# A five-layer graph network on one core: eight weight chunks of the first layer's second product split into fp32r parts, and the constant products between the steps taken out

**Profile.** The page is one execution under the profiler, slowest core; times in us unless marked ns, Lnnn a source line. Parts: engine busy times, 40 slices in busy tenths (PEclk is TensorE's granted clock), DMA queues, the critical chain, the costliest instruction groups (busy, mean ns, idle before and its releaser), DMA issues.

```text
span 439.4 us, 5594 instructions
## 1 busy us (share of the span) xinstructions
PE 414.5 (94%) x2082; PEld 324.6 (74%) x2082; DVE 262.1 (60%) x559; ACT 161.8 (37%) x232; POOL 16.2 (4%) x25
## 2 busy tenths in 40 slices
PE   6997999999999999999999999998999989988983
PEld 3574778877866766886699989995465679987952
DVE  3977796678343579874254451152685656468755
ACT  2133534424112324641178861101134227374411
POOL 1090000000000000000000000000000000000000
PEclk9998999999999999999999969999999999999999
DMA  8999999999986508999990004494999939400001
GB/s 289 372 400 401 399 395 392 380 388 357 358 283 229 215 1 311 375 401 369 402 344 1 1 0 145 145 312 160 280 344 341 396 119 324 179 1 1 0 0 37
DMA packets 40766, 108.15 MB, mean 246 GB/s; under 512 B 4266, under 2 KB 4887, under 8 KB 40484
## 3 DMA queue, kind: packets, MB, share of 16 engines
q1 hardware_dynamic: 40308, 107.78, 67.1%
q10 hardware_dynamic: 432, 0.02, 0.1%
HBM read 107.40 MB, written 0.39 MB: 245 GB/s over the span
## 4 chain that ended last, share of the span: by engine, by line
PE 63%; issue 20%; DVE 8%; DMA 3%; ACT 2%; SPq 2%; POOL 0%; POOLq 0%; DVEq 0%; ACTq 0%
PE AC L483 14%; PE HP L497 6%; PE HP L483 5%; PE AC L770 5%; DMA raw<-L_gnn_W_dram 3%; PE AC L619 3%; PE TP L592 3%; PE SB L896 2%; PE AC L850 2%; PE HP L880 2%; PE TP L880 2%; PE SB L483 2%; PE TP L841 2%; PE AC L759 2%; PE AC L497 1%
## 5 line engine op out<-in xcount | busy, mean ns | idle before, releaser
L1452 DVE TENSOR_TENSOR parts<-raw,parts 128x1152 fp32r<-128x1152 f32 x46 | 61.4, 1377 | 21.7 <-ACT parts L1101 21.3
L483 PE MATMUL AC<-raw,elT 128*128 128x384 f32 x216 | 74.3, 495 | 0.0
L497 PE MATMUL HP<-parts 128*128 128x384 f32 x306 | 58.2, 343 | 1.7 <-DVE parts L1452 1.4
L483 PEld LDWEIGHTS AC<-raw,elT 128*128 128x128 f32 x216 | 40.4, 194 | 25.2 <-issue 2.2
L497 PEld LDWEIGHTS HP<-parts 128*128 128x128 f32 x306 | 52.8, 188 | 4.2 <-DVE parts L1452 2.0
L1101 ACT ACTIVATE parts<-raw 128x1152 fp32r<-128x1152 f32 x46 | 51.1, 1157 | 7.1 <-PE HP L497 5.1
L483 PE MATMUL HP<-raw,xT 128*128 128x384 f32 (+1 forms) x108 | 41.8, 534 | 0.3 <-ACT xT L1090 0.3
L483 PEld LDWEIGHTS HP<-raw,xT 128*128 128x128 f32 x108 | 19.7, 190 | 16.2 <-issue 9.1
L1483 DVE CUSTOM_DVE_ANT_0 tmp<-Hs,G 128x768 f32<-128x768 f32 (+1 forms) x24 | 22.1, 923 | 13.4 <-ACT Hs L1139 12.8
L1159 ACT ACTIVATE tmp<-tmp 128x768 f32<-128x768 f32 (+1 forms) x12 | 9.3, 772 | 47.3 <-DVE tmp L1517 47.3
L1757 DVE TENSOR_TENSOR parts<-tmp,parts 128x768 fp32r<-128x768 f32 x16 | 15.3, 958 | 18.0 <-ACT parts L1292 18.0
(11 more groups left out here) (261 smaller groups left out, 647.5 us busy)
## 6 DMA issues: line engine op xcount, KB each, us to landing
raw<-L_gnn_W_dram SPq DMA_DIRECT2D x42, 1152.0 KB, 11.0
raw<-L_gnn_W_type_dram SPq DMA_DIRECT2D x12, 1152.0 KB, 6.6
raw<-L_gnn_W_dram SPq DMA_DIRECT2D x16, 768.0 KB, 6.1
raw<-L_gnn_msg_W_dram SPq DMA_DIRECT2D x6, 1152.0 KB, 16.3
raw<-L_gnn_agg_W_dram SPq DMA_DIRECT2D x4, 1152.0 KB, 11.2
G<-L_gnn_a_src_dram SPq DMA_DIRECT2D x7, 384.0 KB, 9.0
G<-L_gnn_a_dst_dram SPq DMA_DIRECT2D x7, 384.0 KB, 11.3
raw<-L_gnn_W_dram SPq DMA_DIRECT2D x6, 384.0 KB, 6.5
```

Of the source, the lines that this page charges most:

```text
L483: last = pe.matmul(o, left(kt), w[:, j, a:b], start=start and j == 0, stop=stop and j == k - 1)
L497: return pe.matmul(o, x[:, kt * P:(kt + 1) * P], w[:, j, :], start=start and first, stop=stop and final)
L1452: dve.tensor_tensor(lo_of(k), half_of(k), hi_of(k).bitcast(F32), ALU.subtract).then_inc(ev("lo_made"), 1)
```

**Timings so far.**

| | before |
|---|---|
| median of 3 runs | 439.05 us (438.9 to 439.92) |
| the profiled execution's own time | 441.67 us |
| its span | 439.4 us |
| mean granted TensorE clock | 0.987 |
| TensorE matmul busy | 414.5 us (94%) |
| VectorE busy | 262.1 us (60%) |
| ScalarE busy | 161.8 us (37%) |
| GpSimd busy | 16.2 us (4%) |
| HBM read | 107.40 MB, 245 GB/s over the span |

**Reference program.**

```python
...
        h = (x @ W).reshape(n, heads, out_ch)
        alpha_src = jnp.einsum('nhc,hc->nh', h, a_src)
        alpha_dst = jnp.einsum('nhc,hc->nh', h, a_dst)
        e = jax.nn.leaky_relu(alpha_src[src] + alpha_dst[dst], NEG_SLOPE)
...
        alpha = p / denom[dst]
        msg = h[src] * alpha[:, :, None]
        out = jax.ops.segment_sum(msg, dst, num_segments=n)
        return out.reshape(n, heads * out_ch) + b
...
        h = gat_conv(x, src, dst, W1, a_src1, a_dst1, b1, H1, D)
        h = jax.nn.elu(h)
        out = gat_conv(h, src, dst, W2, a_src2, a_dst2, b2, 1, D)
        return out
...
    x = _layernorm(x + _L0_gnn_ref(x, edge_index, L0_gnn_W1, L0_gnn_a_src1, L0_gnn_a_dst1, L0_gnn_b1, L0_gnn_W2, L0_gnn_a_src2, L0_gnn_a_dst2, L0_gnn_b2), axis=-1)
    x = _layernorm(x + _L1_gnn_ref(x, edge_index, edge_attr_32, node_type_6, ...), axis=-1)
    x = _layernorm(x + _L2_gnn_ref(x, edge_index, ...), axis=-1)
    x = _layernorm(x + _L3_gnn_ref(x, edge_index, edge_type_3, ...), axis=-1)
...
```

**Modification.** In the first layer, the first W2 chunk of heads 2 to 5 and both chunks of heads 6 and 7 (eight chunks, sixteen halves) are split as the W1 chunks are, with the ELU's output split too (`ehi`, `elo`). The order of ScalarE's and VectorE's steps in that layer is new; the bias is added by ScalarE (`z_out`, from PSUM) for heads 0 to 6, by VectorE for head 7 as before. The attention rows of heads 1 to 3 are loaded spread over the partitions, as those of the other heads are, and GpSimd's broadcasts are gone. One set of transposes (`turn_nodes(1)`) moves between the halves of a product, and in the last layer a few conversions and copies are placed elsewhere. Every call of `keep_busy`, 89 products in all, is removed.

```diff
...
+W2FIRST = 2
...
-        SPLIT += [(L0W1[i, a], h) for i in range(FIRST + 1, H0) for a in range(2) for h in range(2)]
+        for i in range(FIRST + 1, H0):
+            SPLIT += [(L0W1[i, a], h) for a in range(2) for h in range(2)]
+            if i - LAG >= W2FIRST:
+                SPLIT += [(L0W2[i - LAG, 0], h) for h in range(2)]
+        SPLIT += [(L0W2[H0 - 2, a], h) for a in range(2) for h in range(2)]
+        SPLIT += [(L0W2[H0 - 1, a], h) for h in range(2) for a in range(2)]
...
+        ehi = parts[:, 4 * CHUNK + 2 * D:4 * CHUNK + 3 * D]
+        elo = parts[:, 4 * CHUNK + 3 * D:4 * CHUNK + 4 * D]
...
-                for g in range(4, G0F + 1):
+                for g in range(3, G0F + 1):
...
-                if n in (2, 3, 4):
-                    load_arow(n - 1)
+                for g in (1, 2):
+                    if n == 3 * g + 2:
+                        load_arow(g)
...
-
-            def keep_busy(n, bank):
-                for _ in range(n):
-                    pe.matmul(bank[:, 0:P], ones[:, :], ident[:, :], start=True, stop=True)
...
+                if (n, 0) in SPLIT:
+                    for h in range(2):
+                        w2_half(g, a, h, n)
+                    return
...
+            def w2_half(g, a, h, n):
+
+                pe.wait_ge(ev("elu_lo"), elu_parts(g, a))
+                split_half(AC[:, h, 0:HALF], n, h, False, g == H0 - 1 and a == 1, ehi, elo)
...
-                keep_busy(5, SB[:, 1, :])
...
-                keep_busy(3, SB[:, 1, :])
...
-            w2(H0 - 2, 0, L0W2[H0 - 2, 0], False, False)
+            g = H0 - 2
+            w2_half(g, 0, 0, L0W2[g, 0])
             aggregate_T(H0 - 1)
-            w2(H0 - 2, 1, L0W2[H0 - 2, 1], False, False)
+            w2_half(g, 0, 1, L0W2[g, 0])
+            w2(g, 1, L0W2[g, 1], False, False)
...
+            g = H0 - 1
+            for h in range(2):
+
+                for a in range(2):
+                    w2_half(g, a, h, L0W2[g, a])
+                if h == 0:
+                    edge_transposes(2)
+                    edge_transposes(3)
...
-            keep_busy(2, SB[:, 0, :])
...
+                dense(halves(HP), left_h, L1M[a], range(3 * a, 3 * a + 3), a == 0, a == 1,
+                      between=(lambda: turn_nodes(1)) if a == 0 else None)
...
-            keep_busy(6, TP[:, 1, :])
...
-            keep_busy(28, SB[:, 0, :])
...
-            keep_busy(12, SB[:, 0, :])
...
-            keep_busy(2, SB[:, 1, :])
...
-            keep_busy(2, TP[:, 0, :])
...
-            keep_busy(12, TP[:, 0, :])
...
-            keep_busy(8, SB[:, 0, :])
...
-            keep_busy(2, SB[:, 1, :])
...
-            keep_busy(5, SB[:, 1, :])
...
-            keep_busy(2, AC[:, 1, :])
...
+            def z_out(g):
+
+                act.wait_ge(ev("summed"), g + 1)
+                act.wait_ge(ev("elu"), g)
+                for k in range(KT):
+                    c = g * KT + k
+                    ins = act.activation(tmp[:, 0, k * P:(k + 1) * P], block_of(TP, k), ACT.Identity, bias=biasT[:, c:c + 1])
+                ins.then_inc(ev("z"), 1)
...
+            def elu_hi(g, a):
+
+                act.wait_ge(ev("elu"), g + 1)
+                if g > W2FIRST:
+                    if a == 1 and g == H0 - 1 or a == 0:
+                        act.wait_ge(used, L0W2[g - 1, a] + 1)
+                act.activation(half(ehi, a), half(elbuf(g), a), ACT.Copy).then_inc(ev("elu_hi"), 1)
...
-                if g < H0 - 1:
-                    hi_chunk(L0W1[g + 1, 0])
+                if g - LAG >= W2FIRST:
+                    hi_chunk(L0W2[g - LAG, 0])
+                hi(L0W1[g + 1, 0], 0)
                 h_out(g, L0W1[g, 1])
-                if g < H0 - 1:
-                    hi_chunk(L0W1[g + 1, 1])
+                hi(L0W1[g + 1, 0], 1)
+                z_out(g - 1)
+                hi(L0W1[g + 1, 1], 0)
                 elu_exp(g - 1)
                 expo(g)
-            turned_out(H0 - 1)
-            elu_exp(H0 - 1)
+                hi(L0W1[g + 1, 1], 1)
+                if g - 1 >= W2FIRST:
+                    elu_hi(g - 1, 0)
...
+                if h == 0:
+                    for i in range(2):
+                        hi(L3W[2, 0, 0], i)
...
+            def zmin(g):
+                dve.wait_ge(ev("z"), g + 1)
+                done(dve.tensor_scalar(tmp[:, 1, :], tmp[:, 0, :], 0.0, None, ALU.min), "zmin")
+
+            def elu_lo(g, a):
+                dve.wait_ge(ev("elu_hi"), elu_parts(g, a))
+                dve.tensor_tensor(half(elo, a), half(elbuf(g), a), half(ehi, a).bitcast(F32), ALU.subtract).then_inc(ev("elu_lo"), 1)
...
-                    lo_chunk(L0W1[g + 1, 0])
+            for g in range(3, H0 - 1):
+                if g - LAG >= W2FIRST:
+                    lo_chunk(L0W2[g - LAG, 0])
+                lo(L0W1[g + 1, 0], 0)
                 dots(g)
-                if g < H0 - 1:
-                    lo_chunk(L0W1[g + 1, 1])
-                elu_in(g - 1)
+                lo(L0W1[g + 1, 0], 1)
                 scores(g)
+                zmin(g - 1)
+                lo(L0W1[g + 1, 1], 0)
+                weights(g)
+                lo(L0W1[g + 1, 1], 1)
                 elu_end(g - 1)
-                weights(g)
+                if g - 1 >= W2FIRST:
+                    elu_lo(g - 1, 0)
                 if g == 6:
                     dve.wait_ge(ev("ld_edge"), 16 * 5)
                     done(dve.tensor_scalar(eb2[:, :], eb2[:, :], -1.0, None, ALU.mult), "eb2_neg")
...
-            for g in SPREAD:
-                pool.wait_ge(ev(f"vrow{g}"), 32)
-
-                pool.wait_ge(ev("weights"), 1)
-                for j in range(2):
-                    pool.partition_broadcast(arow(g)[j], vrow(g)[j]).then_inc(ev("vectors"), 1)
-                pool.wait_ge(ev("vectors"), 2 * g)
...
```

More of the change, by code:

```diff
@@ L283, in arow @@
             return [G[:, 2 * (g % 3) + j, 0:width(g)] for j in range(2)]
-        SPREAD = (1, 2, 3)
         def loads_of(g):
[L289 to L294, removed]
+            return g // 3 + 1
         def hbuf(g):
@@ L329, in chunk_part, with elu_parts @@
         def chunk_part(n):
-            return 0 if n in [L1D["out_W", 0]] + [L0W1[i, 0] for i in range(H0)] + [L3W[y, r, 0] for y in (1, 2) for r in range(REL)] else 1
+            return 0 if n in [L1D["out_W", 0]] + [L0W2[i, 0] for i in range(H0)] + [L0W1[i, 0] for i in range(H0)] + [L3W[y, r, 0] for y in (1, 2) for r in range(REL)] else 1
+        def elu_parts(g, a):
+            if g < H0 - 2:
+                return g - W2FIRST + 1
+            return H0 - 2 - W2FIRST + 2 * (g - (H0 - 2)) + a + 1
         def first_halves(k):
@@ L363, in load_arow @@
             def load_arow(g):
[L364 to L367, removed]
                 if g < G0F:
@@ L461, in wait_chunk, with dense @@
                 pe.wait_ge(raw_landed[n % RAW], 16 * (n // RAW + 1))
-            def dense(outs, left, n, kts, start, stop, mid=None, halves_out=None):
+            def dense(outs, left, n, kts, start, stop, mid=None, halves_out=None, between=None):
                 k, c = shape_of(n)
@@ L485, in dense, with split_half @@
                         last.then_inc(ev(halves_out), 1)
+                    if between and i == 0:
+                        between()
                 last.then_inc(used, 1)
-            def split_half(o, n, h, start, stop, late=None):
+            def split_half(o, n, h, start, stop, left_hi=xhi, left_lo=xlo, late=None):
                 k = SPLIT.index((n, h))
@@ L500, in split_half @@
                     for j in range(m):
-                        product(xhi, hi_of(k), j, j == 0, False)
+                        product(left_hi, hi_of(k), j, j == 0, False)
                     for j in range(m):
-                        product(xhi, lo_of(k), j, False, False)
+                        product(left_hi, lo_of(k), j, False, False)
                     pe.wait_ge(ev(late[0]), late[1])
                     for j in range(m):
-                        last = product(xlo, hi_of(k), j, False, j == m - 1)
+                        last = product(left_lo, hi_of(k), j, False, j == m - 1)
                 else:
                     for j in range(m):
-                        product(xhi, hi_of(k), j, j == 0, False)
-                        product(xhi, lo_of(k), j, False, False)
-                        last = product(xlo, hi_of(k), j, False, j == m - 1)
+                        product(left_hi, hi_of(k), j, j == 0, False)
+                        product(left_hi, lo_of(k), j, False, False)
+                        last = product(left_lo, hi_of(k), j, False, j == m - 1)
                 if h == 0:
@@ L813, in _ @@
                 pe.wait_ge(ev("hT"), a + 1)
-                dense(halves(HP), left_h, L1M[a], range(3 * a, 3 * a + 3), a == 0, a == 1)
-                if a == 0:
-                    turn_nodes(1)
+                dense(halves(HP), left_h, L1M[a], range(3 * a, 3 * a + 3), a == 0, a == 1,
```

(101 more changed lines are left out.)

**After the run.** Slower: a run takes 0.61% more time than it did.

| | before | after |
|---|---|---|
| median | 438.3 us (436.49 to 441.25, 20 runs) | 440.93 us (438.75 to 442.48, 20 runs) |
| ratio after / before, 95% interval | | 1.0061 (1.0043 to 1.0079) |
| the profiled execution's own time, span | 441.67 us, 439.4 us | 440.94 us, 439.1 us |
| mean granted TensorE clock | 0.987 | 0.954 |

The change made the kernel 0.6% slower; 438.0 us had been forecast.

The account below looks back on a forecast made before the run. TensorE's own work was taken to bound the stage of the first layer's heads. Sum: 439.0 - 6.0 (split) - 3.5 (early stall) - 1.0 (chain) + 1.5 (waits) + 8.0 (clock) = 438.0 us, range 431 to 445.

Parts of the forecast that it names:

- The removal: Ends of networks: without constant products four ends go idle before dense work; 8 us lost, about 1 us won.
- 1 us won on the chain: A few constant products stand on the chain of waits; removing them was to win about 1 us.
- Each fall: Four emptied ends: each clock fall costs 1.6 to 3.3 us, 6.5 to 13 us together, taken as 8.
- the strongest one against it: Ends: every one falls longer, small path products run at half clock; 13 us lost, 443 us; chance of slower 0.37.
- ends near 292, 350, 380 and 425 us: Four places that become mostly idle before dense work once the constant products are gone.
- The split: First layer's heads: eight W2 chunks split into fp32r products save 0.75 us each, 6.0 us on the path.
- the early stall: TensorE's 2.4 us wait for head 1's weights plus 1.6 us lost at clock 0.5; 3.5 of 4.0 us won.
- new waits: First layer's heads: handoffs ScalarE, VectorE, TensorE over four slots, and the last activations' split, cost 1.5 us.

**Why the prediction was wrong.**

The main cause: taking out the 89 constant products costs 10.5 us, more than the 7.9 us that the rest of the change wins. The changed kernel with all of them put back takes 430.43 us, without them 440.93 us; the kernel before takes 438.3 us, without them 447.04 us. The price comes mainly through the clock: without the products TensorE's clock falls to 0.50 at the ends where they stood and stays there into the dense work behind.

- **The removal was the step that failed.** The prediction priced it at a net 7.0 us: 8 us lost to the clock, 1 us won on the chain. It measured 10.5 us on the changed kernel and 8.7 us on the kernel before; how that divides between the clock and the chain is not shown. A gain of 1.0 us was forecast and a loss of 2.6 us measured: of these 3.6 us, 3.5 us are this term.
- **Its size came from the wrong yardstick.** Each fall was taken to cost 1.6 to 3.3 us, from two falls of the kernel before that lasted 3.2 and 6.6 us. Those stood behind a stall of 2.4 us and behind a stretch where TensorE was only partly idle. At the emptied ends the changed kernel's clock was low, mostly 0.50, for 10.5 us each: 289.5 to 300, 351 to 361.5 and 388.5 to 399 us. TensorE was busy for 6.0, 7.8 and 6.7 us of those, 20.5 us in all, and half of that, some 10 us, is what full speed would have saved. The same three ends fell in every other trace that lacks their products, for 7 to 11 us each, and in none that has them. The 10 us are an upper bound, as not all of that work is on the path. This is the case that the forecast itself named as the strongest one against it, at 13 us lost and 443 us in all: the ends fall for longer, and the small products inside them run at half clock. In the middle of the fourth network three transposes took 0.90 us, and 0.55 us with the products put back; six small products took 2.13 us, and 1.14 us.
- **Its places were half right.** The forecast named ends near 292, 350, 380 and 425 us. With only the 28 products ahead of the third network put back, the changed kernel took 438.58 us, 2.35 us less; with only the 44 of the third network's end and the middle of the fourth, 434.47 us, 6.5 us less. The last end pays nothing: from the last layer's second product to the last transposes of weights it takes 26.7 us without its nine products and 26.8 us with them, and even with all products back the clock falls behind it (0.50 at 424 to 428 us), when TensorE has no work left. One place was missed: ahead of the second network, where two products are gone, the clock fell at 153 to 157 us, and the stretch from there to 193 us took 40.9 us in place of the 39.5 us with all products back. That those two products are the cause is not shown: they were not put back alone, and the kernel before without its constant products, which lacks them too, did not fall there and took 39.5 us.
- **The direction of the mechanism was right.** Idle ends, then a low clock in dense work, then a longer path: at the third network's start the first 12 matrix product records took 7.62 us without the products and 5.43 us with them. The Trainium skill, page "TensorE: Matmul & The Clock Gate", section "What's actually happening", says that the throttled state is the default and activity releases it; the trace agrees, with 0.50 at 290 us after idle time from 287 us, and 1.00 from 300 us after 6 us of dense work.
- **The other terms came out right in sum, and not one by one.** The split (6.0 us), the early stall (3.5 us) and new waits (-1.5 us) were to win 8.0 us; put together with all products back the rest of the change wins 7.9 us. That agreement is luck. A W2 chunk did fall from 3.87 to 3.13 us, 0.74 us against 0.75 forecast. But from the turning of head 3's weights to the end of the first network the kernel before took 87.8 us, the changed kernel with all products back 85.0 us: 2.8 us won, not 6.0 - 1.5. TensorE's busy time in that stretch fell by 4.6 us (87.5 to 82.95) and its idle time rose by 1.8 us (0.3 to 2.05), so the new waits were near their forecast and the split saved less; why less is not shown. The last layer, some of whose conversions and copies were placed elsewhere and for which the sum had nothing, won 2.6 us: from its second product's transposes to the last transposes of weights it takes 26.7 us (403.31 to 430.03), and 26.8 us with all products back; before it took 29.4 us (400.98 to 430.35).
- **The early stall was misread.** The forecast saw GpSimd's broadcasts vanish and shorten VectorE's chain, but not what takes their place: the attention rows now come spread out by DMA, in a queue that is already full (398 to 400 GB/s from 22 to 44 us). In the changed kernel's profiled execution head 2's row held VectorE for 5.6 us, TensorE stood still for 2.4 us at 48 to 51 us in place of 35 to 37 us, and head 3's weights were turned at 68.0 us in place of 67.7 us. Not every execution pays that: in the one profiled with all products back, whose code is the same up to there, the wait was 4.2 us, the stall 1.6 us, no fall followed, and the weights were turned at 65.3 us. With that row issued three chunks earlier, and nothing else changed, the wait fell to 0.6 us and head 3's weights were turned at 64.8 us. The time then was 439.89 us, too close to 440.93 us to say what that is worth.

**What to carry to other kernels.**

Work that only keeps TensorE busy is not free to remove: its price in these traces is up to half of the TensorE work that runs, on the path, before the clock is back (up to 3.0 us at the third network's start by the trace, 2.35 us measured), so look at how much dense work follows the idle end and price a long empty end by a long fall, not by one seen behind a short stall. The same test shows which filler is useless: where nothing dense follows, as at this kernel's end, a fall costs nothing. When a small load is widened to spare an engine, ask where it stands in the DMA queue and which engine stops, in program order, behind it.

**What the runs showed of the hardware.**

One and the same stretch can meet a fall of the clock or not. Windows at the entry of the second network's last products, first of the kernel before, then of the kernel before without constant products, which issues the same work there at the same times up to 257.4 us:

```profile
256.00:258.00 2.00, 1.42 (x7) 1.10 (x8) 0.56 (x1) 0.49 (x1) 0.00 (x0) 0.75 0.00 0
258.00:260.00 2.00, 1.97 (x10) 1.60 (x9) 0.67 (x2) 1.69 (x3) 0.00 (x0) 0.50 0.00 0
```

```profile
256.00:258.00 2.00, 1.42 (x10) 1.10 (x10) 0.56 (x1) 0.54 (x2) 0.00 (x0) 1.00 0.00 0
258.00:260.00 2.00, 1.66 (x15) 1.45 (x14) 1.03 (x2) 2.00 (x3) 0.00 (x0) 1.00 0.00 0
```

TensorE is busy for the same 1.42 us in the first window, with the clock at 0.75 in one and at 1.00 in the other; up to 257.0 us both traces have the same records, and in the rest of the window the slower clock gets fewer done (7 in all, against 10). From 257.37 us to the last split products of the second network, with no constant product between, the first took 28.4 us and the second 25.7 us. The times of the kernel before, 436 to 441 us, fit such falls coming and going, with mean clocks of 0.995 to 0.997 below 437.5 us and 0.986 to 0.993 above 438 us; its profiled execution, with 0.987, was one of the long ones. A trace of one execution can thus show a cost that others do not have, and two single traces should not be subtracted from each other without looking at where the clock fell.

VectorE was slower beside GpSimd. The same minimum over 768 elements, first of the kernel before, while GpSimd cleared a buffer just behind its broadcasts, then of the kernel after, where GpSimd does nothing at that time (timelines of VectorE and GpSimd):

```profile
32.45 1.37 POOL L1945 MEMSET lay<- 1x1536 f32 x1
32.86 1.39 DVE L1517 TENSOR_SCALAR tmp<-tmp 128x768 f32<-128x768 f32 x1
```

```profile
29.86 0.56 DVE L1565 TENSOR_SCALAR tmp<-tmp 128x768 f32<-128x768 f32 x1
```

The Trainium skill, page "SBUF — State Buffer", section "Who interferes with whom", says that VectorE and GpSimd share a port pair that one of them holds for a whole instruction; 1.39 us beside 0.56 us agrees with it.
